# A two-layer graph kernel: where the inverse roots of the degrees are spread, and the order of setup, coefficients and stores

### What is the reference?

```python
# layer 1: graph convolution with symmetric degree norm, batch norm, residual
deg  = segment_sum(ones, dst);  dinv = rsqrt(deg)
h    = x @ W
agg  = segment_sum(h[src] * (dinv[src] * dinv[dst])[:, None], dst) + b
y    = relu(agg)
y    = gamma * (y - mean(y, 0)) * rsqrt(var(y, 0) + 1e-5) + beta
x    = layernorm(x + y)
# layer 2: 32 edge types, 8 bases
coef = w_comp[edge_type]
msg  = sum_b (x[src] @ weight[b]) * coef[:, b, None]
r    = relu(segment_sum(msg * norm, dst) + bias)
out  = layernorm(x + r)
```

### What does the change do?

- The setup scales the rows right behind the degrees; the key tables and the packed window starts come after.
- The 25 x 128 values of `dinv` are stored one by one in device memory and read back to all partitions as `dinv_cols`, behind the store of the scaled rows. Before, TensorE spread them between layer 1 and the product with W0 and ScalarE copied them out.
- TensorE computes the coefficients of ring 1 of layer 2 ahead of ring 0's first tiles, not behind its last.
- The last eight tiles of layer 2 go through the bases and the adds in one step instead of two.
- The result is stored two blocks at a time.

```diff
+        dinv_cols = sb("dinv_cols", [P, HB * P], F32)
...
             sp.wait_ge(s_apart, 1)
             load_types(sp, 1)
+
+            by_row = x1_dram[0:HB, :]
+            with nc.allow_non_contiguous_dma("one number a node, once"):
+                sp.dma_start(by_row.rearrange("h p -> p h"), dinv[:, :]).then_inc(s_dinvst, 16)
+            sp.wait_ge(s_dinvst, 16)
+            sp.dma_start(dinv_cols[:, :], by_row.rearrange("h p -> (h p)").partition_broadcast(P)).then_inc(s_dinvld, 16)
+            sp.wait_ge(s_dinvld, 16)
...
-            for h in range(HB):
-                if h % 4 < 2:
-                    sp.wait_ge(s_outr, h // 4 * 2 + h % 4 + 1)
-                else:
-                    sp.wait_ge(s_outrb, h // 4 * 2 + h % 4 - 1)
-                n = block_rows(h)
-                for r0, r1 in ((0, n // 16 * 16), (n // 16 * 16, n)):
-                    if r1 > r0:
-                        sp.dma_start(out[h * P + r0:h * P + r1, :], Y[r0:r1, h, :]).then_inc(s_out, 16)
-            sp.wait_ge(s_out, 16 * (HB + 1))
+            for q in range(HB // 4):
+                for made, h in ((s_outr, 4 * q), (s_outrb, 4 * q + 2)):
+                    sp.wait_ge(made, 2 * q + 2)
+                    sp.dma_start(out[h * P:(h + 2) * P, :].rearrange("(h p) f -> p h f", p=P),
+                                 Y[:, h:h + 2, :]).then_inc(s_out, 16)
+            sp.wait_ge(s_outr, HB // 2 + 1)
+            for r0, r1 in ((0, NTAIL // 16 * 16), (NTAIL // 16 * 16, NTAIL)):
+                sp.dma_start(out[(HB - 1) * P + r0:(HB - 1) * P + r1, :], Y[r0:r1, HB - 1, :]).then_inc(s_out, 16)
+            sp.wait_ge(s_out, 16 * (HB // 2 + 2))
...
-            for q in range(QH):
-                hs, cols = four(q)
-                act.wait_ge(s_dbcmm, q + 1)
-                a.copy(Xs_all[:, cols], ring_ps[q % 4][:, 0:cols.stop - cols.start]).then_inc(s_dbc, 1)
...
             pe.wait_ge(s_cnt, n_pass * (NB * BATCH) + 4)
-            for q in range(QH):
-                hs, cols = four(q)
-                if q >= 4:
-                    pe.wait_ge(s_dbc, q - 3)
-                for j in range(hs.stop - hs.start):
-                    last = t.matmul(ring_ps[q % 4][:, j * P:(j + 1) * P],
-                                    dinv[:, hs.start + j:hs.start + j + 1].to_broadcast([P, P]), ident[:, :],
-                                    start=True, stop=True)
-                last.then_inc(s_dbcmm, 1)
-
             pe.wait_ge(s_lw, 16 * 6)
-            pe.wait_ge(s_dbc, QH)
...
                 coefs(w * RINGS)
                 whole_pick(w, 0, 0)
+                pe.wait_ge(s_S, w * (2 * RINGS) + 4)
+                coefs(w * RINGS + 1)
                 tiles_of(w, 0, first)
                 sources(1, w * RINGS * 2 + 4)
                 whole_pick(w, 0, 1)
                 tiles_of(w, 0, second)
-                coefs(w * RINGS + 1)
                 whole_pick(w, 1, 0)
...
-                for q in second:
-                    tiles_of(w, RINGS - 1, range(q, q + 1))
-                    through_bases(w, RINGS - 1, RINGS - 2 + q, range(q, q + 1), 3 - q)
+                tiles_of(w, RINGS - 1, second)
+                through_bases(w, RINGS - 1, RINGS - 1, second, 1)
...
             dve.wait_ge(s_edges, 4)
-            pair_starts().then_inc(s_two, 1)
-            done(v.tensor_scalar(int_a[:, :], src_i[:, 0:TILES], 127, None, ALU.bitwise_and))
-            done(v.tensor_copy(keylo[:, 1, :], int_a[:, :]))
-            done(v.tensor_scalar(int_a[:, :], src_i[:, 0:TILES], 7, None, ALU.logical_shift_right))
-            done(v.tensor_copy(src_hi[:, :], int_a[:, :]))
-            make_keys()
             dve.wait_ge(s_deg, 1)
             done(v.reciprocal(dinv[:, :], dinv[:, :]))
...
                 v.tensor_tensor(Xp[2][:, hs, :], diff[:, hs, :], Xp[1][:, hs, :], ALU.subtract).then_inc(s_xs, 1)
+
+            done(v.tensor_scalar(int_a[:, :], src_i[:, 0:TILES], 127, None, ALU.bitwise_and))
+            done(v.tensor_copy(keylo[:, 1, :], int_a[:, :]))
+            done(v.tensor_scalar(int_a[:, :], src_i[:, 0:TILES], 7, None, ALU.logical_shift_right))
+            done(v.tensor_copy(src_hi[:, :], int_a[:, :]))
+            make_keys()
+            pair_starts().then_inc(s_two, 1)
...
+            dve.wait_ge(s_dinvld, 16)
             for q in range(QH + 1):
                 if q < QH:
                     hs, cols = four(q)
-                    dve.wait_ge(s_dbc, q + 1)
                     dve.wait_ge(s_y, q + 1)
-                    v.tensor_tensor(Y_all[:, cols], ring_ps[q % 4][:, 0:cols.stop - cols.start], Xs_all[:, cols],
+                    v.tensor_tensor(Y_all[:, cols], ring_ps[q % 4][:, 0:cols.stop - cols.start], dinv_cols[:, cols],
                                     ALU.mult).then_inc(s_yev, 1)
...
-                add_tiles(w, RINGS - 1, RINGS, range(HALF, HALF + QUAD), 1)
-                add_tiles(w, RINGS - 1, RINGS + 1, range(HALF + QUAD, RING), 0)
+                add_tiles(w, RINGS - 1, RINGS, range(HALF, RING), 1)
```

More of the change, by code:

```diff
@@ L66, in gnn_kernel @@
     PICKS = (HALF - 1, RING - 2)
-    STEPS = RINGS + 2
+    STEPS = RINGS + 1
     GROUPS = P // R
@@ L292, in gnn_kernel @@
         s_zero = sem("s_zero")
-        s_dbc = sem("s_dbc")
+        s_dinvst = sem("s_dinvst")
+        s_dinvld = sem("s_dinvld")
         s_stat = sem("s_stat")
@@ L311, in gnn_kernel @@
         s_bnorm = sem("s_bnorm")
-        s_dbcmm = sem("s_dbcmm")
         s_froot = sem("s_froot")
@@ L1345, in add_tiles @@
                 at = []
-                n = min(HALF, len(tiles))
-                for j0 in range(tiles.start, tiles.stop, n):
-                    at += starts(i * RING + j0, n)
+                for j0 in range(tiles.start, tiles.stop, HALF):
+                    at += starts(i * RING + j0, HALF)
                 dve.wait_ge(s_add, w * STEPS + step + 1)
```

### What did one profiled run look like?

How to read it: one execution, slowest core, us unless ns; L and a number is a source line. 1 busy time by engine, 2 the same in 40 slices (tenths; PEclk the granted TensorE clock), 3 DMA queues, 4 the chain that set the end, 5 groups by cost and what they waited for, 6 DMA issues and landing times.

```text
span 754.5 us, 17139 instructions
## 1 busy us (share of the span) xinstructions
PE 624.2 (83%) x5034; PEld 497.8 (66%) x5034; DVE 580.1 (77%) x1861; ACT 267.3 (35%) x623; POOL 513.9 (68%) x591
## 2 busy tenths in 40 slices
PE   3178999999986189899999999988988999999781
PEld 1146999889973056676777666666666677767581
DVE  7997999999847978877777777777777677777336
ACT  2285777777715732112211212112112221111203
POOL 2017777777786466777777777777777777777742
PEclk9999999999998579999999999999999999999955
DMA  6042222222210222222222222222222222221202
GB/s 166 0 146 80 76 78 78 78 77 76 80 46 0 89 74 59 69 66 66 71 75 66 66 66 66 68 68 66 66 66 66 66 76 70 67 67 52 67 19 86
DMA packets 37284, 52.56 MB, mean 70 GB/s; under 512 B 11107, under 2 KB 25066, under 8 KB 37258
## 3 DMA queue, kind: packets, MB, share of 16 engines
q0 software_dynamic: 17792, 36.47, 17.2%
q1 hardware_dynamic: 16676, 13.60, 6.1%
q10 hardware_dynamic: 2790, 2.20, 1.1%
HBM read 46.62 MB, written 5.60 MB: 69 GB/s over the span
## 4 chain that ended last, share of the span: by engine, by line
POOL 33%; issue 21%; DVE 21%; PE 10%; DMA 9%; ACT 2%; DVEq 2%; POOLq 1%; ACTq 1%; SPq 0%
POOL keys_room L557 30%; DMA keys_room<-x_dram,idx 7%; DVE keys_room L1130 6%; POOL late L467 3%; DVE oh_src L1129 3%; PE ring_ps L947 2%; DVE sum L1151 2%; PE z_ps L961 2%; PE misc L915 2%; DVE Y L1151 1%; PE z_ps L812 1%; DMA late<-xs_dram,idx 1%; DVE stats L1273 1%; DMA Xs<-in_src_dram 1%; PE ring_ps L858 1%
## 5 line engine op out<-in xcount | busy, mean ns | idle before, releaser
L557 POOL DMA_INDIRECT keys_room<-x_dram,idx x364 | 345.8, 950 | 119.4 <-issue 107.7
L915 PE MATMUL misc<-Xparts,sum 128*128 128x384 bf16 x1300 | 230.4, 329 | 3.4 <-DVE keys_room L1300 3.3
L1291 DVE TENSOR_TENSOR sum<-misc,node_id 128x3200 bf16<-128x3200 f32 x53 | 184.7, 3486 | 14.6 <-PE misc L903 14.5
L915 PEld LDWEIGHTS misc<-Xparts,sum 128*128 128x128 bf16 x1300 | 128.6, 100 | 78.0 <-DVE keys_room L1300 4.5
L727 ACT COPY late<-ring_ps 128x384 f32<-128x384 f32 x104 | 49.5, 478 | 324.7 <-PE ring_ps L947 324.7
L947 PE MATMUL ring_ps<-room,keys_room 128*128 128x96 f32 x832 | 128.4, 283 | 40.7 <-DMA keys_room<-x_dram,idx 40.6
L947 PEld LDWEIGHTS ring_ps<-room,keys_room 128*128 128x128 f32 x832 | 114.3, 193 | 58.9 <-DMA keys_room<-x_dram,idx 52.7
L812 PE MATMUL z_ps<-room,Xparts 128*128 128x216 bf16 x1200 | 151.9, 257 | 0.3 <-ACT room L646 0.3
L467 POOL DMA_INDIRECT late<-xs_dram,idx x128 | 122.3, 956 | 37.6 <-issue 33.9
L646 ACT CAST room<-ring_ps 128x300 bf16<-128x300 f32 x288 | 113.5, 411 | 36.7 <-PE ring_ps L803 25.7
L1355 DVE TENSOR_TENSOR late<-late,z_ps 128x12 f32 x416 | 69.7, 168 | 65.0 <-PE z_ps L961 11.3
(11 more groups left out here) (184 smaller groups left out, 470.8 us busy)
## 6 DMA issues: line engine op xcount, KB each, us to landing
types<-in_edge_type_dram SPq DMA_DIRECT2D x111, 64.0 KB
keys_room<-x_dram,idx POOLq DMA_INDIRECT x364, 2.5
late<-xs_dram,idx POOLq DMA_INDIRECT x128
x_dram<-Xs SPq DMA_DIRECT2D x6, 256.0 KB
out_dram<-Y SPq DMA_DIRECT2D x24, 64.0 KB
xs_dram<-Xparts SPq DMA_DIRECT2D x1, 1248.0 KB
xs_dram<-Xparts SPq DMA_DIRECT2D x1, 1056.0 KB
W<-in_L_gnn_weight_dram ACTq DMA_DIRECT2D x1, 512.0 KB, 5.8
```

The source lines that it names most:

```text
L557: g.indirect_dma_start(G[:, q, :], None, x1_dram[:, :], bass.IndirectOffsetOnAxis(ap=idx[:, b, j:j + 1], axis=0)).then_inc(s_g[q], 16)
L915: last = t.matmul(misc[0][:, 0:3 * D], oh_pick[:, n, h, :], Xparts[:, h, :, :].rearrange("p c f -> p (c f)"), start=(h == 0), stop=(h == H ...
L1291: v.tensor_tensor(oh_pick[:, n, :, :], misc[1][:, n * P:(n + 1) * P].unsqueeze(1).to_broadcast([P, HB, P]), node_id[:, :].unsqueeze(2).to_ ...
```

### What were the times without the change?

| | |
|---|---|
| time, median of 3 runs | 755.0 us (752.93 to 758.01) |
| profiled execution: time / span | 756.32 us / 754.5 us |
| TensorE matmul busy | 624.2 us (83%) |
| VectorE busy | 580.1 us (77%) |
| GpSimd busy | 513.9 us (68%) |
| ScalarE busy | 267.3 us (35%) |
| chain that ended last, by engine | GpSimd 33%, issue 21%, VectorE 21%, TensorE 10%, DMA 9% |
| chain, largest line | gathers of layer 2 (L557), 30% |

### What was expected?

The prediction took GpSimd's serial row gathers to pace the middle of both layers; savings of 3 + 1.6 + 4 + 2.5 + 2.5 = 13.6 us gave 741.5 us, range 737 to 748.

### Faster or slower?

The kernel now needs 0.71% less time.

The kernel after the change takes 749.46 us (median of 11 runs, 748.78 to 750.03), the kernel before 754.23 us beside it (median of 11, 752.91 to 759.21). The ratio is 0.9929, 95% interval 0.9911 to 0.9946: 0.7% faster, 4.8 us by the medians, where 741.5 us was forecast.

What follows compares the result with a forecast made beforehand.

Steps and rivals of the forecast that it cites:

- The five terms: Whole kernel: savings of 3 (setup), 1.6 (join), 4 (early coefficients), 2.5 (joined products) and 2.5 us (stores), sum 13.6.
- The setup: Before layer 1: scaling rows ahead of the key tables lands them sooner and starts the gathers sooner, saving 3 us.
- I count 3 us: Setup: of about 5 us off the scaled rows' landing, 3 us counted, as tables now precede the one-hots.
- The danger that was named: Transfers hold up layer 1's first gathers and idle TensorE drops its clock in the join: 759 us; slower given 0.02.
- The join: Between layer 1's merge and layer 2: product with W0 no longer waits for ScalarE's copies of the spread, saving 1.6 us.
- it waits for the adds alone: 1.6 us: Join: without ScalarE's copies, only the adds hold back the product with W0, saving 1.6 us.
- The early coefficients: Start of layer 2: ring 1's coefficients made earlier remove GpSimd's 4.98 us gap before the second ring, saving 4 us.
- less about 1 us: Layer 2: a new wait one ring later takes back about 1 us of the removed gap.
- The joined products: End of layer 2: one of two 3.64 us quarter products goes, the joined one awaits the last gather; 2.5 us saved.
- The stores: End of the kernel: half as many stores issued, saving 2.5 us.
- issued for 12.17 us from 740.96, past the last row: End of the kernel: issuing the stores runs 12.17 us from 740.96 us, beyond the last row; halving them saves 2.5 us.

### Why the prediction missed

The change made the kernel faster, as forecast, but by 4.8 us and not 13.6. (The five terms add up to 13.6; taken from 755.0 that is 741.4, where 741.5 was written.)

**The main cause of what was measured** is layer 2: the coefficients of ring 1 made earlier, and the last eight tiles taken through the bases in one step. With only these two edits the kernel before fell from 754.19 to 749.41 us, 4.8 us; the whole change fell from 754.23 to 749.46. The setup's new order, the spread and the paired stores together added nothing that the times can tell from zero. That they are worth nothing one by one isn't shown: in the trace of the two edits alone the joined product ran at a granted clock of 1.00 and took 2.02 us, in that of the whole change at 0.50 and 3.73 us, and the new setup brings 0.8 to 2.1 us by the traces.

**The setup, forecast to save 3 us** because rows scaled sooner let the gathers of layer 1 start sooner, showed 1.3 in the trace between the square root of the degrees and the merge of the sums. In three traces with this setup the stretch took 197.53 to 198.37 us, in two with the old one 199.15 and 199.63, so the gain is 0.8 to 2.1. (With the broadcast alone left out it took 199.30, which stays unexplained.) The forecast read the wait ahead of the first gather as the landing of the scaled rows, and rightly: in both traces GpSimd's copy comes 0.63 us behind the last landing. The step that failed is "I count 3 us", which took the whole of an earlier start of the gathers through to the end of layer 1. Two things stand in its place. First, the single-number writes of the spread fell ahead of the first gather and held up that landing: the records show the last of the scaled rows' store at 50.52 us, 6.3 us behind the rest of it (2.6 before). With the writes kept and the broadcast left out, the copy stayed as late; without either it came 1.4 us sooner behind the square root. So the first gather came 26.59 us behind the square root and not 25.18, as with the spread left on TensorE (28.30 before). Second, an earlier start didn't go through to the merge: with the spread left on TensorE the first gather came 3.1 us sooner, as counted, but the stream from the first gather to the last took 162.26 us (161.18 before), and the merge came 2.05 us sooner. The key tables had moved ahead of the one-hots, whose first stands 17.2 us behind the square root (17.0 before), so VectorE and TensorE began layer 1 no sooner. That these two would not give all of it was said. Whether one-hots or products then set layer 1's pace was not settled.

The danger that was named, a kernel of 759 us as the transfers hold up the first gathers and TensorE's clock falls in the join, came true in both its parts and not in its time. TensorE did wait 4.84 us for a gather while the 1.6 MB broadcast came in, and 0.69 us without either transfer. But with both transfers left out the merge came 197.66 us behind the square root, and 197.53 and 197.82 us in two kernels that kept them. Gathers and transfers share the DMA engines: the gather that TensorE waited for until 66.01 us lay beside the broadcast, with the DMA engines 98% busy from 60 to 64 us. The Trainium skill says so under "DMA: Bandwidth & Descriptors", section "Issuing engines are not separate DMA queues": DMAs that different engines start run on the same 16 DMA engines and interleave. The trace agrees, as GpSimd started that gather and SyncE the broadcast.

**The join, forecast to save 1.6 us** because the product with W0 no longer waits for ScalarE's copies of the spread, saved nothing: 35.22 us from the merge to layer 2, and 34.84 and 35.47 in two traces with the old join. The step that failed is "it waits for the adds alone: 1.6 us". The start moved as forecast, but the 25 matmuls that spread the inverse roots (50 in the profile) had also kept TensorE busy during VectorE's last adds. Without them it stood idle for 5.36 us and made its first pair of products with W0 in 2.08 us instead of 1.12, and the next in 1.91 instead of 1.02, at a mean granted clock of 0.69 over the eight us from 224. With 18 matmuls put there whose results nobody reads, the clock was 1.00, the first pair took 1.13 us, and the stretch from the merge to layer 2 fell from 35.22 to 32.86 us, 2.0 below before: with the clock kept up, the 1.6 us and more are there. With the old spread put back on TensorE it was 35.08, and the whole kernel 749.14 us: the copies that it waited for and the clock that it kept cancel. The forecast named the lower clock, but as the far case of a slower kernel, and left it out of the sum. The Trainium skill tells of it under "TensorE: Matmul & The Clock Gate", section "What's actually happening": an idle TensorE is held at 1.2 GHz, and activity lets it up to 2.4. The trace agrees: 1.00 when busy up to the product, 0.69 behind the idle stretch.

**The early coefficients, forecast to save 4 us** as GpSimd's gap of 4.98 us ahead of the second ring goes, saved 2.5 in this trace and 3.1 in the kernel with the layer 2 edits alone. The mechanism was right: the gap ahead of the 15th gather went, and a new wait came one ring later. Mis-sized was the term "less about 1 us". Of the gap the usual 0.30 us between two gathers stays, so 4.7 went. The new wait ahead of the 29th gather was 1.61 us, 1.3 over the usual (1.91 and 1.6 in the kernel with the layer 2 edits alone). And GpSimd's gathers of layer 2 took 346.7 us in all, 0.9 more than before (345.8, as in the kernel with the layer 2 edits alone).

**The joined products, forecast to save 2.5 us** as one of two products of 3.64 us goes, saved 2.3 in this trace, from the last gather to the end of the last add. This step held: the two products before and the joined one after all ran at a granted clock of 0.50. In the kernel with the layer 2 edits alone it was 3.6 us, as the joined product ran at 1.00 there and took 2.02 us and not 3.73.

**The stores, forecast to save 2.5 us** as half as many are issued, saved nothing. The step that failed is that the end was read from the stores, "issued for 12.17 us from 740.96, past the last row". They were, and paired they were done 18.0 us behind the last add and not 20.2. But another chain ended at the same moment before: GpSimd's drain, an instruction at the close of the program, 6.57 us long, ended at 754.3 us when SyncE was done with the stores at 754.2. After, SyncE was done 2.3 us ahead of the drain: freed of the one, the kernel ended by the other. With GpSimd's last four blocks given to VectorE, the stretch from the last add to the end fell from 20.52 to 18.62 us, and the kernel took 747.15 us.

### What carries over to other kernels?

Before an end is shortened, look for what else ends there: the drains and waits at the close of the program are not busy time and stand in no list of costly instructions. Work that looks superfluous on TensorE may be what keeps its clock up for the next stage; taking it away can give back what it saved. And a start that is moved forward helps only as far as the stage behind it keeps its length: here the first gather came 3.1 us sooner, and the stream of gathers took 1.1 us longer.

### What did the runs show of the hardware?

- GpSimd's drain at the close of the program took 6.26 to 6.58 us in every trace, and ended 5.3 to 5.4 us behind GpSimd's last instruction; those of VectorE and ScalarE took 0.2 and 0.5 to 0.7 us.
- The store of 25 x 128 single numbers, 12.5 KB, was issued at 44.11 us, and SyncE could issue the broadcast that waited for it at 57.34 us: 13.2 us. The broadcast of 1.6 MB took 8.8 us to land.
- 5.36 us of idle TensorE ahead of the product with W0 lengthened the stretch from the merge to the first gather of layer 2: it took 34.70 to 35.22 us in the four kernels with that gap, and 32.86 us with 18 matmuls put into it.
- The last products by the bases (16 in the profile, 128x96, fp32) took 3.73 us at a granted clock of 0.50, the lower level, and 2.02 us at 1.00.
